# Attention on one core: TensorE's work in a key tile as score, slot, score, slot, score, score, weighting

## The diff under test

The weighting of the tile before is issued after the fourth score of a tile instead of after its third. The slots of a tile are issued after the first and the second score, where they came after the second and the fourth (with one more after the very first score of the unit). So the repeating order goes from score 2, weighting, score 3, slot, score 0, score 1, slot to score 0, slot, score 1, slot, score 2, score 3, weighting. The number of instructions and the waits' values stay as they were.

```diff
                                     nc.tensor.matmul(bank[0:kn, :], kst[r][at, j // DUO, k0:k0 + kn], qst[r][at, j // DUO, :],
                                                      start=True, stop=True).then_inc(s_ready, 1)
-                                    if j == 2 and t == 0 and behind:
+                                    if j == G - 1 and t == 0 and behind:
                                         pe.wait_ge(exp_done, u * SLOTS + NS)
                                         weigh(u - 1, (r - 1) % RING, KT - 1)
-                                    elif j == 2 and t > 0:
+                                    elif j == G - 1 and t > 0:
                                         pe.wait_ge(exp_done, u * SLOTS + t * G + NS)
                                         if t == 1:
                                             pe.wait_ge(o_free, u + 1)
                                         weigh(u, r, t - 1)
-                                    while done < min(runs, (n + 1) * max(runs, MAXES) // SLOTS + 1):
+                                    due = -(-(2 * t + min(j + 1, 2)) * max(runs, MAXES) // MAXES)
+                                    while done < min(runs, due):
                                         at = done_before + done
                                         if at == MAXES:
                                             pe.wait_ge(loaded[(r + 2) % RING], later)
```

## The computation

```python
def _L0_xattn_ref(q, k, v, Wq, Wo):
    Q = _split(q @ Wq.T, N_HEADS)
    K = _split(k @ Wq.T, N_HEADS)
    V = _split(v @ Wq.T, N_HEADS)
    scores = jnp.einsum('bhqd,bhkd->bhqk', Q, K) / jnp.sqrt(jnp.asarray(d_k, Q.dtype))
    attn = jax.nn.softmax(scores, axis=-1)
    out = jnp.einsum('bhqk,bhkd->bhqd', attn, V)
    ...
    return out @ Wo.T
...
x = x + _L0_xattn_ref(_layernorm(x, axis=-1), ctx_1024, ctx_1024, L0_xattn_Wq, L0_xattn_Wo)
x = x + _L0_ffn_ref(_layernorm(x, axis=-1), ...)
x = x + _L1_xattn_ref(_layernorm(x, axis=-1), ctx_1024, ctx_1024, ...)
x = x + _L1_ffn_ref(_layernorm(x, axis=-1), ...)
```

## The kernel as it stood

| | us |
|---|---|
| median of 3 runs | 2368.86 (2360.86 to 2372.53) |
| the profiled execution, time | 2376.26 |
| the profiled execution, span | 2374.6 |
| TensorE matmuls, busy | 2135.6 (90%) |
| VectorE, busy | 1635.0 (69%) |
| ScalarE, busy | 1230.8 (52%) |
| reduction of the slots on VectorE (L846), busy | 908.2 |
| exponentials on ScalarE (L818), busy | 870.1, idle before them 306.2 |

### Profiler output for the unedited kernel

The page is one execution under the profiler, slowest core; times in us unless marked ns, Lnnn a source line. Parts: engine busy times, 40 slices in busy tenths (PEclk is TensorE's granted clock), DMA queues, the critical chain, the costliest instruction groups (busy, mean ns, idle before and its releaser), DMA issues. The chain is left out here.

```text
span 2374.6 us, 38795 instructions
## 1 busy us (share of the span) xinstructions
PE 2135.6 (90%) x12890; PEld 1295.1 (55%) x12890; DVE 1635.0 (69%) x2321; ACT 1230.8 (52%) x2313; POOL 358.2 (15%) x379
## 2 busy tenths in 40 slices
PE   6958999999999779999978949999999998689999
PEld 5723333434333468899977823333333433478888
DVE  5667887777884254888886668887878783555444
ACT  3306777776777332333223306777767777333332
POOL 2010000000000012666660010000000000023322
PEclk9968999898999789999999958999989899899999
DMA  6792353434340301111205772344352430100001
GB/s 222 275 191 34 57 76 47 69 47 68 54 61 23 83 24 49 37 46 60 58 1 222 201 180 38 46 68 65 49 71 42 63 51 23 47 27 17 24 13 36
DMA packets 89520, 170.20 MB, mean 72 GB/s; under 512 B 30272, under 2 KB 56240, under 8 KB 88344
## 3 DMA queue, kind: packets, MB, share of 16 engines
q1 hardware_dynamic: 85792, 155.23, 31.5%
q0 software_dynamic: 3584, 13.12, 1.6%
HBM read 112.32 MB, written 55.46 MB: 71 GB/s over the span
## 5 line engine op out<-in xcount | busy, mean ns | idle before, releaser
L846 DVE TENSOR_REDUCE a_part_max<-a_run 128x2 f32<-128x1024 f32 x768 | 908.2, 1221 | 223.2 <-PE a_run L691 222.6
L818 ACT ACTIVATE a_prob<-a_score 128x512 f32<-128x512 f32 (+1 forms) x1664 | 870.1, 601 | 306.2 <-PE a_score L747 301.4
L747 PE MATMUL a_score<-a_qst,a_kst 50*128 50x512 f32 (+1 forms) x1664 | 627.5, 470 | 63.9 <-ACT a_max_rows L799 22.2
L747 PEld LDWEIGHTS a_score<-a_qst,a_kst 50*128 50x128 f32 (+1 forms) x1664 | 277.1, 190 | 581.7 <-ACT a_prob L818 478.1
L691 PE MATMUL a_run<-a_kst,a_qst 48*128 48x512 f32 (+1 forms) x2048 | 529.6, 426 | 44.2 <-DVE a_part_max L846 23.2
L728 PE MATMUL a_o_ps<-a_prob,a_va 128*17 128x512 f32 (+1 forms) x3328 | 464.0, 631 | 3.2 <-ACT a_prob L818 1.4
L691 PEld LDWEIGHTS a_run<-a_kst,a_qst 48*128 48x128 f32 x2048 | 259.9, 202 | 114.8 <-DVE a_part_max L846 66.4
L631 POOL TENSOR_TENSOR a_max_cols<-a_neg_max,a_zero 128x16 fp32r<-128x16 f32 x32 | 7.1, 222 | 1152.0 <-DVE a_neg_max L856 1152.0
L1352 ACT ACTIVATE e_hidden<-e_hpre,e_b1c 128x512 f32<-128x512 f32 x64 | 44.0, 719 | 192.3 <-DVE e_hpre L1406 190.1
L1607 DVE TENSOR_TENSOR golden_hidden<-golden_sg,golden_ups 128x512 f32<-128x512 f32 x64 | 44.0, 688 | 127.4 <-PE golden_ups L140 84.0
L728 PEld LDWEIGHTS a_o_ps<-a_prob,a_va 128*17 128x17 f32 (+1 forms) x3328 | 56.5, 96 | 115.1 <-issue 62.2
(11 more groups left out here) (210 smaller groups left out, 2323.1 us busy)
## 6 DMA issues: line engine op xcount, KB each, us to landing
a_kst<-kparts SPq DMA_DIRECT2D x192, 200.1 KB, 7.4
kparts<-p_parts SPq DMA_DIRECT2D x32, 800.5 KB, 5.1
vals<-p_vst SPq DMA_DIRECT2D x8, 1768.0 KB, 10.6
a_va<-vals SPq DMA_DIRECT2D x32, 442.0 KB, 10.8
cx<-in_ctx POOLq DMA_DIRECT2D x8, 1536.0 KB, 10.8
a_qst<-qparts SPq DMA_DIRECT2D x192, 64.0 KB, 7.6
qparts<-p_parts SPq DMA_DIRECT2D x32, 256.0 KB, 4.3
e_srow<-score_rows SPq DMA_DIRECT2D x8, 1024.0 KB, 7.9
```

The costliest lines, as they stand in the source:

```text
L747: nc.tensor.matmul(bank[0:kn, :], kst[r][at, j // DUO, k0:k0 + kn], qst[r][at, j // DUO, :], start=True, stop=True).then_inc(s_ready, 1)
L818: nc.scalar.activation(prob[(t % 2 if t < KT - 1 else 2) * G + j][0:kn, :], score[(r + t * G + j) % NS][0:kn, :], ACT.Exp, scale=SCALE).th ...
L846: ins = nc.vector.reduce_max(part_max[r][:, at:at + DUO, a], run[n % NRS][:], AX_X)
```

## Expected

It took a chain of waits in the attention stages, not engine capacity, to set the tile at 2.60 us, unchanged; irregular tiles would add about 0.3 us in some 30 units, 9 us, giving 2377 us, between 2358 and 2398.

## On the chip

The kernel now needs 1.4% more time.

| | before | after |
|---|---|---|
| median of the timed runs, us | 2366.28 (2360.86 to 2372.53) | 2398.38 (2386.96 to 2410.15) |
| ratio, 95% interval | | 1.0135 [1.0071, 1.0200] |
| span of the profiled execution, us | 2374.6 | 2385.3 |
| mean granted TensorE clock of that execution | 0.928 | 0.924 |

The account below looks back on a forecast made before the run.

Parts of the forecast that it names:

- no change: Whole kernel: time within 0.5% of the kernel before, chance 0.50; slower by over 0.5% had 0.38, faster 0.12.
- the step from a score to its exponential: Last step of an ordinary attention tile's chain of waits: 0.54 us, taken as the same in the new order.
- An ordinary tile gains nothing: Ordinary attention tiles: the new loop again sums 0.65 + 0.43 + 0.98 + 0.54 = 2.60 us.
- The tile that turns the maxima: Irregular tile of each unit: turn, copy and gaps precede score 0; 3.85 to 4.05 us against 3.80, loss near 0.15.
- The tile that turns the output: Irregular tile of each unit, 3.72 us before: score 3 now stands between score 2 and the weighting, loss near 0.2 us.
- The copy of the output: Copy of 0.58 us that delayed the weighting by 0.1 us; now delays exponential 0 by about as much.
- The sum of these irregular tiles: Irregular tiles of each unit together: about 0.3 us lost in some 30 units, 9 us.
- The way to the other side: Ordinary tiles: score 3 released sooner than score 2 was, say 2.54 us a tile, 2351 us; faster by over 0.5% had 0.12.

## Afterwards

### Why the prediction was wrong

The forecast was 2377 us, 2358 to 2398, and the kernel took 2398.38, just over the upper end; a second set of runs gave 2405.53. The direction it leaned to beside "no change" was slower, at 0.38. Two steps failed: TensorE's clock was no term of the sum, which put it at nothing without a reason, and the step from a score to its exponential was taken over at 0.54 us where it became 0.60 in part of the tiles.

The main cause of the loss is TensorE's clock at the end of the two attention stages. There the max slots have run out, and TensorE has little beside scores and weightings. With the new order its granted clock fell to the lower level, 1.2 GHz, in three of the four such stretches in two traces; they took 62.0, 64.8 and 64.7 us, and 45.3 us where it did not fall. In the one trace of the kernel before one fell in part (52.4 us) and one not (44.2 us). When these tiles alone were given spare matmuls that nobody reads, the clock stayed at 1.00 in them, and the changed kernel's time fell from 2398 and 2406 us to 2366.45, that of the kernel before from 2364.63 to 2353.18. So 32 to 39 us of the changed kernel's time hung on them and 11 of the old one's: 20 to 28 us of the 32 to 37 us between the two. The clocks of whole runs say the same: 0.913 to 0.918 in the median with the new order and 0.930 to 0.933 with the old, where 0.010 is worth some 15 us (2352.75 us at 0.940 and 2368.07 at 0.930 for the kernel before).

The Trainium skill, page "TensorE: Matmul & The Clock Gate", section "What's actually happening", says that the clock has a half and a full level set by how busy the engine has been; the rows agree, 0.50 and 1.00 and nothing between them but averages. The same page, section "A second HAM failure mode: psum-queue depth-cycling", tells of a kernel whose short idle times between groups of matmuls made the clock swing. The tiles without slots have such idle times, and in the kernel before the clock swung there: in layer 0 it was 0.51 from 755 to 765 us, 1.00 from 770 to 780 and 0.63 from 780 to 790. In the changed kernel's layer 1 it did not come back: it stayed at 0.50 from 1981 us to the end of the stage.

The steps of the forecast, one by one. Of the 16 units of a layer, nine (3 to 11) run in a hardware loop, and seven are written out one after another.

- "An ordinary tile gains nothing": the loop only changes its members, exponential 0, score 3, weighting, score 0 in place of exponential 3, score 2, weighting, score 3, 2.60 us both. This was right in the nine looped units of a layer (2.59 to 2.60 us). It was wrong in the seven that are written out, where the tile took 2.65: the step from the score behind the weighting to its exponential was taken over at 0.54 us and measured 0.60. Exponential 3 waits for its score alone, but exponential 0 waits for a weighting too, and in the units written out the trace has the wait for the score as an instruction of its own ahead of it. With three sets of probability tiles, and the wait for the weighting moved to the third exponential, the tile was 2.59 us again; with a second wait put on exponential 3 of the kernel before, its tiles rose from 2.59 to 2.65. This cost is about 9 us over both layers by the tiles.
- The tile that turns the maxima was forecast at 3.85 to 4.05 us in place of 3.80, a loss near 0.15, and took 3.92. Of these 0.12 the second wait is 0.06: with three sets of probability tiles it took 3.86. So the number came out, but the mechanism forecast made up only 0.06 of it.
- The tile that turns the output was forecast to lose 0.2 us, as score 3 was put behind score 2. It took 3.75 us in place of 3.72. The two scores use different halves of the contraction rows and started together; the term was nil.
- The copy of the output was forecast to delay the chain by about as much as before. The tile with it took 2.73 us from exponential 3 to exponential 3 before, and 2.68 from exponential 0 to exponential 0 after. About right.
- The sum of these irregular tiles, 0.3 us a unit and 9 us in 30 units, was therefore wrong: a looped unit took 36.1 us in both kernels. (2368.86 and 9 are also 2378, not 2377.) That the time at one clock came out near the forecast (10.7 us apart at a clock of 0.923) was luck, one error making up for another.
- The way to the other side, a score 3 released sooner than score 2 had been, did not come: both stood 0.65 us behind the start of the exponential.

What stays open is why the clock falls sooner in this order, when the tiles without slots hold the same matmuls. The second wait is not needed for it: without it the clock fell as before, and those stretches took 66.1 and 66.2 us. Yet the second wait alone in the old order gave stretches of 59.1 and 53.8 us, and the slots' new places alone 58.1 us each. TensorE's busy share does not tell the cases apart: where the clock fell after 1980 us in the changed kernel, it had been busy 7.80 of the 10 us ahead; from 750 to 760 us of the same trace it was busy 7.96 of 10 and the clock stayed at 1.00; and in the kernel before the clock fell after 10 us (745 to 755) with 8.54 busy. No run told which of the gaps between a tile's matmuls counts.

### What to carry to other kernels

Redraw the loop that sets a tile with the new order, and then count the waits of the instruction that now starts it: a second wait that cost nothing on an exponential behind queued work cost 0.06 us a tile once that exponential stood on the chain. Look beside the ordinary tiles at the stretches where filler work has run out, and read their granted clock in more than one execution: here tiles that waited on a chain took 2.65 us at full clock and 4.10 at half, and spare matmuls off the chain took 11 us off the kernel before, where the reordering gained nothing. When a program's times spread by over 1%, compare kernels at one clock too before a difference is put down to instructions.
